# A four-layer conditioned transformer on eight cores: outputs evicted in quarters, table loads moved, one exponential per block, and a new instruction order

## The diff under test

- In SELF2, CROSS2 and CROSS3 each group of four heads has its own copy out of PSUM ("save"), of 128 columns and not 512, and the groups alternate between the two `outputs` tensors. The turns of the output wait for one copy at a time.
- A table load is placed ahead of the instruction before which the scheduler's ScalarE idles longest, between the last user of the old table and the first of the new.
- In CROSS2 and CROSS3 the evictions `hT`, `onT` and `q` are VectorE's. 
- The MLP of CROSS2 is two pieces of two chunks each; its last product waits for a piece at a time.
- For the 13 score blocks in the table `ONE_EXP` (two in CROSS2, two in CROSS3, nine in CROSS0 and WINDOW) VectorE subtracts the extremum into SBUF and ScalarE applies one exponential to the whole block, where it had one for each head or window.
- The addition of an output bias is a piece of its own on GpSimd ("bias"), placed earlier, and `gate` work is waited for in two halves.
- The scheduler's lags, ranks and filler share, and the tables of who evicts which turned block, all have new values, so every engine's order changes over the whole kernel.

```diff
+CHUNKS = [2 if s == CROSS2 else NI for s in range(NSTAGE)]
...
+    if s >= SELF2:
+        return [("pv", u, g, kt), ("save", u, g)]
+    last = kt == (T - 1 if s == SELF0 else 0) and g == G - 1
+    return [("pv", u, g, kt)] + ([("save", u, 0)] if last else [])
+
+
+def saves_of(u):
+    return [("save", u, g) for g in range(G if u[0] >= SELF2 else 1)]
...
-    out = [("oT", u, t) for t in range(TQ[s])] + [("onT", u), ("proj", u)]
+    out = bias_of(u, 0) + [("oT", u, t) for t in range(TQ[s])] + [("onT", u), ("proj", u)]
     if s in MLP_AFTER:
-        out += normed_by(u, 1) + [("hT", u, 1)]
-        out += [(n, u, i) for i in range(NI // HB[s]) for n in (("ha", "hb") if LAYER[s] == 1 else ("ha",))]
+        out += normed_by(u, 1) + [("hT", u, 1)] + bias_of(u, 1)
+        out += [(n, u, i) for i in range(NI // CHUNKS[s]) for n in (("ha", "hb") if LAYER[s] == 1 else ("ha",))]
...
-TK_LAG = 2
-TK_LAGS = {4: 4, 2: 2, 6: 3, 5: 3, 1: 2}
-MX_AHEAD = 3
+TK_LAG = 3
+TK_LAGS = {4: 4, 2: 3, 6: 4, 5: 3, 1: 2}
+MX_AHEAD = 1
...
         if name == "onT" and s in (SELF0, WINDOW):
+            before[x].append(("gate", 0))
+        if name == "bias":
+            before[x].append(("gate", 0 if s < TOPK16 else NGB - 1))
+        if name == "v" and s == WINDOW or name == "down" and s == TOPK16:
...
+def loads_before(order, idle_before):
+
+
+    users = [x for x in order if table_of(x)]
+    out = {}
+    for x, y in zip(users, users[1:]):
+        if table_of(x) != table_of(y):
+            between = order[order.index(x) + 1:order.index(y) + 1]
+            out[max(reversed(between), key=lambda z: idle_before.get(z, 0.0))] = table_of(y)
+    return out
...
-FILL_PART = 0.5
+FILL_PART = 0.672
...
-LAG = 4
-SKEW = 2
-SLACK = 0.069
-MATED, MATE_SLACK = 0.217, 0.954
-KIND_RANK = {'k': -0.224, 'pv': 0.295, 'tk': -0.086, 'kstack': -0.833, 'stack': -0.362, 'ln': -0.88, 'v': 0.575, 'm': -0.012, 'down': -1.16, 'hb': -0.634, 'ha': 0.303, 'save': -0.97, 'oT': 0.193, 'q': -0.074, 'ex': 0.005}
+LAG = 0
+SKEW = 3
+SLACK = 0.0
+MATED, MATE_SLACK = 0.325, 1.19
...
-EX_ON_V = [[0, 0, 0, 0], [2, 11, 10, 14], [10, 14, 10, 10], [0, 8, 0, 0], [7100], [7], [1]]
-WINDOW_ON_V = {'q': [0, 0, 0, 0], 'k': [1, 0, 0, 1]}
+STACK_RANK, STACK_HASTE = 0.168, 0.55
+ASIDE_RANK = 1.285
+RANK = [[0.213, 1.274, 0.57, 1.582],
+        [-0.225, 1.01, 0.524, 0.723],
+        [1.109, 0.669, 0.152, -0.11],
+        [1.814, -0.749, 0.242, -1],
+        [1.12, -0.11, 0.21, -0.378],
+        [-0.091, 1.739, 0.004, 0.711],
+        [0.696, 1.103, -0.065, 0.642]]
+NO_BANK = ("bias", "ln", "lnx", "cn", "cnx", "stack", "m", "tkend", "keep", "kb", "out", "ex", "pv", "save")
+
+
+EX_ON_V = [[0, 0, 0, 0], [6, 7, 15, 8], [5, 10, 11, 6], [12, 4, 11, 0], [55302], [11], [5]]
+WINDOW_ON_V = {'q': [0, 0, 0, 0], 'k': [1, 1, 1, 0]}
+ONE_EXP = [[0, 0, 0, 0], [3, 1, 12, 0], [5, 0, 8, 8], [0, 0, 0, 0], [0], [3], [9]]
+def one_exp(x):
+
+    return x[0] == "tk" and x[1][0] not in (TOPK16, SELF2) and ONE_EXP[x[1][0]][x[1][1]] >> x[2] & 1 == 1
+
+
 def reader(x):
 
     if x[0] in ("q", "k"):
-        return "V" if x[1][0] in FULL or x[1][0] == WINDOW and WINDOW_ON_V[x[0]][x[1][1]] else "S"
+        return "V" if x[1][0] in FULL + (CROSS2, CROSS3) or x[1][0] == WINDOW and WINDOW_ON_V[x[0]][x[1][1]] else "S"
     if x[0] in ("kstack", "qstack"):
         return "V" if x[1][0] == SELF2 and x[2] else "S"
-    return "S" if x[0] in ("hT", "ck", "mT", "tk", "onT", "ha") else "V"
+    if x[0] in ("hT", "onT"):
+        return "V" if x[1][0] >= CROSS2 else "S"
+    return "S" if x[0] in ("ck", "mT", "tk", "ha") and not one_exp(x) else "V"
...
+        def output(u, g):
+
+            return outputs[(TURNS.index(u) + (g if u[0] >= SELF2 else 0)) % OUTPUTS]
...
+                    part = slice(n * P, (n + 1) * P) if s >= SELF2 else slice(0, S)
+                    act.copy(OG[:, b, part], output(x[1], n)[:, part]).then_inc(saved.sem, 1)
...
+                if one_exp(x):
+                    (s, b), n = x[1:]
+                    act.wait_ge(emptied_by_vector.sem, emptied_by_vector[x])
+                    all_ = unturned(b, n)[:, 0:CB[s] * KEYS[s]]
+                    act.activation(all_, all_, ACT.Exp, scale=-1.0).then_inc(exps_made.sem, 1)
...
+                if x in LOAD_BEFORE:
+                    load_table(LOAD_BEFORE[x])
                 do(x)
-                if x in NEXT_TABLE:
-                    load_table(NEXT_TABLE[x])
...
+                if name == "hT":
+                    (s, b), which = x[1:]
+                    mod = MOD_OF[s, which]
+                    n = tiles_of(s, which) * P
+                    dve.wait_ge(empty, emptied_by_vector[mod_piece(mod)])
+                    dve.tensor_scalar(hT[:, b, 0:n], src[:, 0:n], M[:, mod, 1:2], M[:, mod, 0:1], ALU.mult, ALU.add)\
+                       .then_inc(empty, 1)
+                if name == "onT":
+                    s, b = x[1]
+                    dve.tensor_copy(OT[:, b, 0:NQ[s]], src[:, 0:NQ[s]]).then_inc(empty, 1)
+                if name == "q" and x[1][0] in (CROSS2, CROSS3):
+                    s, b = x[1]
+                    if s == CROSS2:
+                        dve.tensor_copy(QC[:, b, 0:NQ[s]], src[:, 0:NQ[s]]).then_inc(empty, 1)
+                    else:
+                        dve.tensor_scalar(QC[:, b, 0:NQ[s]], src[:, 0:NQ[s]], col("qc3"), None, ALU.add).then_inc(empty, 1)
...
+                    least = shift[:, b, n % PQ_SLOTS[b], 0:CB[s]]
+                    scores = src[:, 0:CB[s] * KEYS[s]].rearrange("p (i k) -> p i k", i=CB[s])
+                    dve.tensor_reduce(least, scores, AX, ALU.min).then_inc(max_found.sem, 1)
+                    if one_exp(x):
+                        if n >= PQ_SLOTS[b]:
+                            dve.wait_ge(scored.sem, scored[("ex", u) + item_range(s)[n - PQ_SLOTS[b]]])
+                        dve.wait_ge(max_found.sem, max_found[x])
+                        to = unturned(b, n)[:, 0:CB[s] * KEYS[s]].rearrange("p (i k) -> p i k", i=CB[s])
+                        dve.tensor_tensor(to, scores, least.unsqueeze(2).broadcast_to([P, CB[s], KEYS[s]]), ALU.subtract)\
+                           .then_inc(empty, 1)
...
-                    pe.wait_ge(saved.sem, saved[("save", x[1], G // HB[s] - 1)])
                     for g in range(G):
+                        if g < len(saves_of(x[1])):
+                            pe.wait_ge(saved.sem, saved[("save", x[1], g)])
...
+                            if t == 0 and n % CHUNKS[s] == 0:
+                                wait_emptied(pe, (hidden, x[1], n // CHUNKS[s]))
...
+                if s >= SELF2:
+                    before = saves_of(TURNS[TURNS.index(u) - 1])[-1] if x[2] < OUTPUTS else ("save", u, x[2] - OUTPUTS)
+                    pe.wait_ge(saved.sem, saved[before])
```

More of the change, by code:

```diff
@@ L209, in sums @@
         return []
-    last = kt == (T - 1 if s == SELF0 else 0) and g % HB[s] == HB[s] - 1
-    return [("pv", u, g, kt)] + ([("save", u, g // HB[s])] if last else [])
+    if s >= SELF2:
[4 more added lines that the diff above has]
+    return [("save", u, g) for g in range(G if u[0] >= SELF2 else 1)]
 def maxima_of(u):
@@ L236, in probabilities_of, with bias_row, bias_of @@
     return lead + with_sums(items, s, lambda n: rest[n:n + 1] + (ends[1] if n == last else []))
+def bias_row(u, which):
+    s = u[0]
+    i = GATE_OF.get((s, which))
+    if i is None:
+        return "cp0" if s == CROSS0 else "p3"
+    return i if i in BIASED else None
+def bias_of(u, which):
+    return [("bias", u, which)] if bias_row(u, which) is not None else []
 def post(s, b):
     u = (s, b)
-    out = [("oT", u, t) for t in range(TQ[s])] + [("onT", u), ("proj", u)]
+    out = bias_of(u, 0) + [("oT", u, t) for t in range(TQ[s])] + [("onT", u), ("proj", u)]
     if s in MLP_AFTER:
-        out += normed_by(u, 1) + [("hT", u, 1)]
-        out += [(n, u, i) for i in range(NI // HB[s]) for n in (("ha", "hb") if LAYER[s] == 1 else ("ha",))]
+        out += normed_by(u, 1) + [("hT", u, 1)] + bias_of(u, 1)
+        out += [(n, u, i) for i in range(NI // CHUNKS[s]) for n in (("ha", "hb") if LAYER[s] == 1 else ("ha",))]
         out.append(("down", u))
@@ L270 @@
          "qs": ("hT",), "v": ("hT",), "stack": ("k", "ks", "q", "qs"), "kstack": ("stack",), "qstack": ("stack",),
-         "m": ("mx",), "mT": ("m",), "save": ("pv",), "oT": ("save",), "onT": ("oT",), "proj": ("onT",), "ha": ("hT",), "hb": ("ha",),
-         "down": ("ha", "hb")}
+         "m": ("mx",), "mT": ("m",), "save": ("pv",), "oT": ("save",), "onT": ("oT",), "proj": ("onT", "bias"), "ha": ("hT",), "hb": ("ha",),
+         "down": ("ha", "hb", "bias")}
 def steps(x):
@@ L284, in steps @@
                               SELF2: (0.43, 0.6, 0.59), CROSS2: (0.64, 0.51, 0.83)}.get(s, (0.51, 0.51, 0.83))
+        if one_exp(x):
+            search, exps = search + 0.5, 0.46
         return [("T", turn), ("V", search), ("S", exps)]
@@ L304, in steps @@
```

(91 more changed lines are left out.)

30 lines of the change are left out of this document (8 added, 22 removed), and 2 rows, old and new, of the table n.

## What the kernel has to compute

```python
# layer 0: full self attention (SELF0), then cross attention (CROSS0) and a GELU MLP
# layer 1: attention in windows of 64, shifted by 32 (WINDOW), cross attention over the
#          16 best of 77 keys (TOPK16), SwiGLU MLP
# layer 2: self attention with rotary embedding and a mask (SELF2), cross attention (CROSS2), MLP:
self_out = _attn(q, k, v, attn_mask) @ attn_out_W
x  = x + g_msa * self_out
xc = _ln(x, normc_w) * (1 + sc_x) + sh_x
x  = x + g_x * (_attn(xc @ cq_W, kc, vc, cond_kv_mask) @ co_W)
xm = _ln(x, norm2_w) * (1 + sc_mlp) + sh_mlp
x  = x + g_mlp * (gelu(xm @ mlp_W1 + mlp_b1, approximate=True) @ mlp_W2 + mlp_b2)
# layer 3: cross attention alone (CROSS3)
scores = einsum('bqhd,bkhd->bhqk', q, k) / sqrt(dh)
return x_q + (einsum('bhqk,bkhd->bqhd', softmax(scores), v).reshape(B, Lq, H) @ Wp + bp)
```

## The kernel as it stood

| | before |
|---|---|
| time, median of 3 | 319.17 us (318.24 to 441.66) |
| profiled execution | 319.13 us, span 317.3 us on the slowest core |
| the cores' spans | 313.4 to 317.3 us |
| granted TensorE clock, mean by core | 0.972 to 0.983 |
| TensorE busy (fillers included) | 286.1 us, 90% |
| of that, fillers | 53.6 us |
| VectorE / ScalarE / GpSimd busy | 214.0 / 201.0 / 89.2 us |

### Its profile

How to read it: one execution, slowest core, us unless ns; L and a number is a source line. 1 busy time by engine, 2 the same in 40 slices (tenths; PEclk the granted TensorE clock), 3 DMA queues, 4 the chain that set the end, 5 groups by cost and what they waited for, 6 DMA issues and landing times.

```text
span 317.3 us, 8312 instructions; the slowest of 8 cores (313.4 to 317.3 us)
## 1 busy us (share of the span) xinstructions
PE 286.1 (90%) x3034; PEld 188.7 (59%) x3034; DVE 214.0 (67%) x862; ACT 201.0 (63%) x554; POOL 89.2 (28%) x140
## 2 busy tenths in 40 slices
PE   8599989999999979999999999598889999878776
PEld 3258546555666657777666766265569767534432
DVE  5846989589870246456789895979969979433231
ACT  5370575868689867977958964367735266526353
POOL 5000046520230054007274461666641100000110
PEclk9976899999999999999999999879999999999999
DMA  6799000000000000000000000000000000000000
GB/s 154 247 311 342 10 2 3 3 3 2 1 5 4 2 0 2 3 2 2 3 2 2 4 0 3 0 3 1 2 0 3 2 0 2 4 0 0 2 1 8
DMA packets 3032, 9.05 MB, mean 29 GB/s; under 512 B 739, under 2 KB 1968, under 8 KB 2608
## 3 DMA queue, kind: packets, MB, share of 16 engines
q1 hardware_dynamic: 2760, 8.48, 8.7%
q10 hardware_dynamic: 232, 0.05, 0.1%
HBM read 8.41 MB, written 0.07 MB: 27 GB/s over the span
## 4 chain that ended last, share of the span: by engine, by line
PE 51%; DVE 25%; ACT 11%; POOL 6%; issue 5%; DMA 1%; DVEq 0%; ACTq 0%; POOLq 0%
PE bank L1444 12%; DVE mmax L1359 4%; PE outputs L1741 4%; PE bank L1688 3%; PE bank L1557 3%; PE bank L1496 3%; PE bank L1597 3%; PE bank L1636 3%; PE bank L1460 3%; ACT PQ_others L1104 2%; DVE left L1384 2%; ACT L989 2%; POOL xhat L910 2%; POOL rstd L905 2%; PE bank L1582 2%
## 5 line engine op out<-in xcount | busy, mean ns | idle before, releaser
L1460 PE MATMUL bank<-spread_out 128*128 128x512 bf16 (+11 forms) x214 | 53.6, 328 | 3.9 <-ACT PQ_others L1104 1.4
L905 POOL TENSOR_TENSOR rstd<-veps,half_neg 128x1 f32<-128x1 f32 x27 | 15.1, 560 | 137.1 <-DVE veps L1172 137.0
L1359 DVE TENSOR_REDUCE mmax<-bank 128x1 f32<-128x512 f32 x64 | 40.9, 682 | 10.8 <-PE bank L1557 10.6
L1005 ACT ACTIVATE PT<-bank 128x512 f32<-128x512 f32 x64 | 34.8, 601 | 8.8 <-PE bank L1688 8.6
L1104 ACT ACTIVATE PQ_others<-bank,shift 128x77 f32<-128x77 f32 (+1 forms) x144 | 33.4, 335 | 8.1 <-DVE shift L1387 5.5
L1104 ACT ACTIVATE PQ<-bank,shift 128x77 f32<-128x77 f32 (+2 forms) x96 | 29.4, 407 | 10.6 <-DVE shift L1366 9.3
L1366 DVE TENSOR_REDUCE shift<-bank 128x4 f32<-128x308 f32 (+2 forms) x56 | 27.1, 515 | 10.7 <-PE bank L1597 8.5
L1460 PEld LDWEIGHTS bank<-spread_out 128*128 128x128 bf16 x214 | 20.5, 103 | 21.6 <-issue 3.2
L1262 DVE COPY PT<-bank 77x512 f32<-77x512 f32 (+2 forms) x32 | 21.7, 681 | 12.6 <-PE bank L1444 11.9
L1007 ACT ACTIVATE PT<-bank 77x512 f32<-77x512 f32 (+2 forms) x40 | 23.2, 596 | 5.3 <-PE bank L1444 4.8
L1444 PE MATMUL bank<-ident,PQ_others 128*77 128x128 f32 (+1 forms) x144 | 22.0, 279 | 3.0 <-POOL PQ_others L922 2.4
(11 more groups left out here) (163 smaller groups left out, 598.7 us busy)
## 6 DMA issues: line engine op xcount, KB each, us to landing
W<-in_w SPq DMA_DIRECT2D x1, 1920.0 KB, 26.2
ada_then_heads<-in_ada SPq DMA_DIRECT2D x1, 1664.0 KB, 10.3
Wg<-in_raw SPq DMA_DIRECT2D x1, 1088.0 KB, 19.0
rows<-in_row SPq DMA_DIRECT2D x1, 896.0 KB, 16.5
context_then_hidden<-in_wc SPq DMA_DIRECT2D x1, 512.0 KB, 13.4
rope<-in_rope SPq DMA_DIRECT2D x1, 512.0 KB, 20.2
vrows<-in_vrow SPq DMA_DIRECT2D x1, 448.0 KB, 12.1
W<-in_w SPq DMA_DIRECT2D x1, 384.0 KB, 19.8
```

The source lines that it names most:

```text
L905: pool.tensor_tensor(rstd[:, b, 0:n], veps[:, b, 0:n], half_neg[:, 0:n], ALU.pow)\
L1005: act.activation(to, frm, ACT.Exp, scale=SCALE).then_inc(ready_by_scalar.sem, 1)
L1359: dve.tensor_reduce(mmax[:, b, t, h:h + 1], src[:, :], AX, ALU.max).then_inc(empty, 1)
L1460: pe.matmul(to[:, 0:n], operands[:, 0:P], operands[:, 0:n], start=True, stop=True)
```

## Timing with the edit

Run time went up by 2.9%.

| | before | after |
|---|---|---|
| time, median | 318.71 us | 327.8 us (327.58 to 328.28) |
| ratio, 95% interval | | 1.0289 [1.0259, 1.0318] |
| profiled execution | 319.13 us | 327.62 us |
| cores' spans | 313.4 to 317.3 us | 315.1 to 325.8 us |
| granted clock, mean by core | 0.972 to 0.983 | 0.958 to 0.984 |

The range of 301 to 316 us does not hold it, and the direction is wrong. Ratios here leave out executions that lie over 1.5% above the fastest of their kernel (441.66 us before) or in which one die of four cores spans over 1% more than the other at a lower clock (three of the six after, the profiled one among them, though all six took 327.58 to 328.28 us), while medians are over all.

What follows compares the result with a forecast made beforehand. The prediction took dependent steps to bound the last 42 us, and instruction order to decide 40 to 235 us, where four streams share the engines. 319.2 - 6.4 (tail) - 4 (new order) = 308.8 us, predicted as 309, range 301 to 316 us.

Steps and rivals of the forecast that it cites:

- -4 us for the new order: Body, 40 to 235 us: the new order acts on about 46 us without needed matmuls; -4 us taken, with a wide spread.
- The strongest way to the other side: Body: order made from assumed durations starves TensorE, +11.5 us, ending at about 324 us; over 2% slower given 0.05.
- Tail: -6.4 us forecast: Last 42 us, a single stream of dependent steps: cuts come off the end almost one for one, -6.4 us in sum.
- Copies in quarters: Tail, three stages: only the last copy and one turn remain behind the last sum, -0.7 us each, -2 us.
- The table load off the chain: Tail: the table load ahead of the GELU moves from the chain into an idle stretch, -1.5 us.
- one exponential for a block: Tail, both stages: one activation after a subtraction replaces a block's four exponentials, halving ScalarE's part, -1.2 us.
- MLP in two pieces: Tail: splitting the MLP overlaps its 1.16 us of matmuls with the GELUs and the product behind, -1 us.
- Evictions on VectorE: Tail: evictions moved to VectorE save some 0.15 us each, -0.7 us.

## Looking back

### Why the prediction was wrong

**The main cause.** The time rose by 9.1 us (318.71 to 327.8), and 5.9 us of it come from a wait in a queue and from what hangs on it. The new order asks for a 6 KB transfer on TensorE while the bulk loads ahead of it in the same queue are still moving; six of eight cores wait for it for 2.0 to 4.2 us, and on five of them TensorE's clock then goes to half. With the last load of weights issued behind that transfer, and nothing else changed, the kernel took 321.86 us. With 3 us of fillers in place of the idle wait, and the data as late as before, it took 324.93 us and the clock stayed up there on all eight cores.

A second fall of the clock comes at the modulation's one-column matmuls. With fillers among them, on top of the late load, the kernel took 320.05 us, 1.8 us less. The kernel before falls at these matmuls too, on all eight cores but for a shorter time (3.4 us on seven of them, against 10.2 to 13.7 us on five cores of the changed kernel), and it was not run with these fillers. So the 1.8 us are a cost of this fall, but how much of it the new order added is not shown.

The landmarks tell the same. SELF2's first score on the slowest core was at 255.8 us before, 266.5 after, 260.6 with the late load, 258.8 with the fillers as well. What stays is 3.0 us at that point. With the new code, the old order and the changed kernel's larger filler share that score came at 257.6 us, so roughly 1.8 of the 3.0 us go with code and fillers and 1.2 us with the order. The split is rough: the slowest core's span of the kernel before varies by itself from 314.4 to 317.6 us between executions. What the four added table loads cost was not tried.

**"-4 us for the new order": the step that failed.** It was derived from 46 us without a needed matmul between 40 and 235 us, as if a share of slack were a gain; the sum had no term for a wait on a transfer or for TensorE's clock, and left out the first 40 us. The new order lost 10.7 us ahead of SELF2 on the slowest core, and 7.7 us of it came back by two changes to what runs before 45 us (266.5 to 258.8); the wait and the first fall lie before 40 us. Even the fastest core, which waited 0.26 us and kept its clock from 20 to 136 us, started SELF2 at 255.8 us, 3.8 us later than the fastest core before: no gain of the order, with its fillers, shows even there. Two things visible before the change would have pointed to the danger: how far the first use of the transfer stood behind its issue (39.8 against 30.5 us), and the granted clock of 0.87 in the first 40 us on the slowest core of before, which shows that this kernel loses its clock in that stretch. The diff cut both the lead of maxima (`MX_AHEAD` from 3 to 1) and the offset of the streams (`LAG` from 4 to 0), and moved the modulation.

**The strongest way to the other side was close in size, not in mechanism.** It put +11.5 us on streams that starve TensorE where they meet in the body, and ended at 324 us. The loss was 10.7 us, but 7.7 us of it came from a queue and a clock: with both set right the same order stood at 258.8 us instead of 266.5. TensorE did not starve between 40 and 235 us: it was busy for 181.97 us there, against 180.80 before. That the sizes are near is luck, and the chance of 0.05 for a time over 2% slower was far too small.

**Tail: -6.4 us forecast, -2.4 us measured.** The direction was right, each term was too large. By the additions into X on the slowest cores, the stretch from the last block of SELF2's sums to its addition shrank from 4.30 to 3.99 us, CROSS2 from 15.00 to 14.18, its MLP from 6.56 to 5.77, CROSS3 from 14.43 to 13.96. Lines of the chain of waits after, CROSS2 and its MLP:

```profile
294.29 0.49 DVE shift L1434
...
294.81 0.49 DVE PQ L1440
...
295.32 0.47 ACT PQ L1076
...
300.87 0.57 PE bank L1533 x3
301.44 0.48 PE bank L1517 x4
...
306.74 1.16 PE bank L1710 x8
307.90 0.68 PE bank L1533 x4
308.57 0.99 PE bank L1722 x8
```

- Copies in quarters, -2 us forecast: the last copy does shrink (0.59 to 0.27 us), but the four turns still run in one block behind it, and fillers (L1533, three of them) stand ahead of the block on the chain. From the end of the sums to the reciprocal it was 1.35 us and is 1.07 us: about 0.8 us over three stages.
- The table load off the chain, -1.5 us, and one exponential for a block, -1.2 us: for the first block the extremum, the subtraction and the one exponential take 1.5 us (294.29 to 295.79), where extremum and four exponentials took 1.56 us (283.75 to 285.31). The load did leave the chain, but behind the first block turns and fillers on TensorE now set the pace. From the first extremum to the end of the sums CROSS2 went from 7.1 to 6.6 us, CROSS3 from 6.5 to 6.3 us: some 0.7 us in all.
- MLP in two pieces, -1 us forecast: 0.8 us measured, with 0.68 us of fillers on the chain between the up and the down product.
- Evictions on VectorE, -0.7 us forecast at 0.15 us each, a price that no row shows: one of `hT` takes 0.42 us on the chain where ScalarE took 0.47, one of `onT` 0.30 against 0.28. They were not worth a term.

**Even the tail's 2.4 us are not free.** With the new code, the old order and the old filler share the time was level with before (ratio 1.0025, interval over 1), since the clock fell in the tail on seven of eight cores: the tail took 42.4 us on one, against 37.1 us on the core without a fall and 39.9 us before. With the larger filler share the clock stayed up there on every core and the tail took 37.8 us, but SELF2's first score then came 1.3 us later on the slowest core (257.6 against 256.3 us), and the time stayed level (ratio 0.9994).

### What to carry to other kernels

Before a re-ordering is priced by slack, look up for each small transfer in a queue with bulk loads when it is issued, what stands ahead of it, and how soon the new order reads it; then put the bulk load that nobody needs yet behind it. In a kernel on eight cores the slowest core sets the time: compare the granted clock of all cores by stretches, in the kernel before as well, because a fall that strikes some of them is paid in every run (here all six executions took 327.58 to 328.28 us, though the slow cores changed). Fillers are a price as well as a shield: check in the chain of waits whether they stand ahead of work that was ready.

### What the runs showed of the hardware that was not expected

- With the last load moved behind the small transfer, TensorE's granted clock fell to half on core 7 with TensorE busy 4.00 of 4 us in every stretch, behind 3.4 us of one-column matmuls (34.27 to 37.7 us). In the kernel before it falls at the same matmuls on all eight cores. Two fillers of 384 columns behind every pair kept it at full there on all eight cores of the profiled execution. The Trainium skill, "TensorE: Matmul & The Clock Gate", section "Part 1: The HAM clock gate", ties the gate to how busy TensorE has been; the profile's busy time is no measure of it here, since 4.00 of 4 us were followed by 0.54.
- The same instructions do not fall on every core: with that load moved, five of eight kept the full clock through the same run. In the changed kernel, core 1, with a fall of some 10 us there, began SELF2 4.0 us later than core 6, which had none.
- An idle wait does not bring a fall on every core either: in the changed kernel core 3 waited 2.13 us for the transfer and kept its clock, core 5 waited 2.02 us and lost it.
- The busy share of a stretch did not foretell a fall in the tail either: with the old order, 6.38 of 8 us in 276 to 284 us went with a fall, and 6.18 of 8 us with none once the filler share was raised. What sets them apart stays open.
